# State scan of a chunked delta rule: one product for two 64-wide units of a batch in place of one product per unit

## The chip, the cores and the metric

One core of one Trainium2 chip runs the whole program. The metric is the device time of one execution in microseconds (us). Times of before are the median of 3 runs; the profile is of one further execution.

## The reference, cut to what matters

The program is a two-layer transformer block. The part that the change touches is the gated delta rule of layer 0: for each batch and head a 16x16 state is carried over 4096 tokens.

```python
def step(state, inp):
    q_t, k_t, v_t, a_t, b_t = inp
    state = a_t[..., None, None] * state
    stored = jnp.einsum('bhij,bhj->bhi', state, k_t)
    delta = b_t[..., None] * (v_t - stored)
    state = state + jnp.einsum('bhi,bhj->bhij', delta, k_t)
    o_t = jnp.einsum('bhij,bhj->bhi', state, q_t)
    return (state, o_t)
...
_, outs = jax.lax.scan(step, state0, (qT, kT, vT, aT, bT))
```

There are 2 batches, 16 heads of 16 columns, 256 columns in all, f32 throughout.

## The kernel before, in words

The recurrence is cut into chunks of 16 tokens. `build_delta_chunks` works out, for every chunk and without the state, the rows w, q, k and u that turn the recurrence into a few products per chunk, and leaves them in device memory. `build_state_scan` (lines 935 to 1222) carries the state over the 256 chunks of a batch, one after another. `build_delta_outputs` and the rest of the program follow. A barrier of all engines stands before and behind each of them, so what the scan takes longer or shorter, the program does.

The scan holds a state of 256 columns per batch as 4 units of 64 columns (4 heads each, block diagonal). A unit `u` has its 64 rows on partitions 0 to 63 (u = 0, 1) or 64 to 127 (u = 2, 3) and lies in half `k = u % 2` of the tile `state[b]` (128 x 2 x 64). A tile is 128 tokens, 8 chunks; the scan has 32 tiles, and each of its 256 steps does both batches. One step:

- Read, TensorE, line 1073: for each batch 4 products, one per unit. The weights are the unit's 32 columns of `wq` (16 tokens of w, 16 of q; 128 partitions, of which the other units' 64 are zero), the moving operand is `state[b][:, k, :]` (128 x 64), and the result goes to the 32 partitions of the unit in `read_ps[b]`.
- Solve, VectorE, line 1160: `solved = u_rows - read_ps`, 128 x 64, once per batch.
- Decay, ScalarE, line 1117: `write_ps = gamma * state`, for each batch 2 activations of 128 x 64. It waits for the state alone.
- Write, TensorE, line 1082: for each batch 4 products, one per unit, added to `write_ps`. The weights are the unit's k (16 partitions, 64 columns), the moving operand its 16 rows of `solved` (64 columns).
- State, VectorE, line 1165: `state = write_ps * block_mask`, 128 x 128, once per batch. The next step begins with it.

The order on TensorE within a step is written by hand: read of batch 0, read of batch 1, write of batch 0, write of batch 1. In chunks 1 to 4 of each tile (`TURN_AT` = 1) it also transposes w and q of the next tile (line 1058, `turn`): one 128 x 128 transpose between the reads and the writes, one behind the writes. What is turned is copied to `wq` in chunks 2 to 5 (`COPY_AT` = 2), half by ScalarE (line 1105), half by VectorE (line 1148); VectorE does it behind the state of batch 1, so it stands ahead of the solve of the next chunk. In chunk 7 VectorE also copies the next tile's decay factors (line 1143).

SyncE issues the loads of `wq_rows`, `k_rows` and `u_rows` (lines 998 to 1006), two tiles ahead; GpSimd issues the stores of `solved` (line 1039). At the start VectorE clears `u_rows`, `wq` and `state` (lines 1133 to 1136), SyncE waits for that (semaphore `cleared`), and TensorE runs 4 products with an identity as weights to prime `write_ps` (line 1091; 128 x 128 weights, 64 moving columns).

The trace has two records of a weight load and two of a matmul for each f32 product.

```python
mm = pe.matmul(read_ps[b][u * QUAD:(u + 1) * QUAD, 0:WIDTH], wq[i][:, b, u, c, :], state[b][:, k, :], ...)
...
mm = pe.matmul(write_ps[b][side_of(u), k, 0:WIDTH], k_rows[i][rows_of(u), b, c, :], solved[i][rows_of(u), b, c, :], ...)
```

Of the kernel before, what the change touches and what calls it, by code (L numbers as in the profile page):

```python
# [10 lines left out]
BATCH, SEQ, DIM = 2, 4096, 256  # L11
TOKENS = BATCH * SEQ
P = 128
HALVES = DIM // P
HEADS, HEAD = 16, 16
CHUNK = 16
# [10 lines left out]
def at(signals):  # L27

    return signals + START
# [118 lines left out]
UNITS, WIDTH = 4, 64  # L148
QUAD = P // UNITS


def unit_column(u):

    return (u % HALVES) * P + (u // HALVES) * WIDTH
# [783 lines left out]
def build_state_scan(nc, d, gamma_last):  # L938

    N = TILE_CHUNKS  # L940
    with ExitStack() as ctx:
        sb = lambda name, shape: ctx.enter_context(nc.sbuf_tensor("ss_" + name, shape, F32))
        ps = lambda name, shape: ctx.enter_context(nc.psum_tensor("ss_" + name, shape, F32))
        sem = Semaphores(nc, ctx, "ss_")
        both = range(2)
        ident = sb("ident", [P, P])
        block_mask = sb("block_mask", [P, WIDTH])
        wq_rows = [sb(f"wq_rows{i}", [P, BATCH, 2, DIM]) for i in both]
        k_rows = [sb(f"k_rows{i}", [P, BATCH, N, WIDTH]) for i in both]
        u_rows = [sb(f"u_rows{i}", [P, BATCH, N, WIDTH]) for i in both]  # L950
        solved = [sb(f"solved{i}", [P, BATCH, N, WIDTH]) for i in both]
        wq = [sb(f"wq{i}", [P, BATCH, UNITS, N, 2 * CHUNK]) for i in both]
        gammas = [sb(f"gammas{i}", [P, BATCH, HALVES, N]) for i in both]
        state = [sb(f"state{b}", [P, HALVES, WIDTH]) for b in range(BATCH)]
        turn_ps = [ps(f"turn_ps{i}", [P, HALVES, 2 * P]) for i in both]
        read_ps = [ps(f"read_ps{b}", [P, 512]) for b in range(BATCH)]
        write_ps = [ps(f"write_ps{b}", [P, HALVES, 512]) for b in range(BATCH)]
        consts, cleared = map(sem, ("consts", "cleared"))
# [18 lines left out]
        SETS = BATCH * 2  # L977
        TURN_AT, COPY_AT, TAKE_AT = 1, 2, 7

        def rows_of(u):  # L980

            return slice(u * QUAD, u * QUAD + CHUNK)

        def side_of(u):

            return slice(u // HALVES * WIDTH, (u // HALVES + 1) * WIDTH)

        sem.start()
        with nc.Block() as block:
            @block.sync  # L990
            def _(sync):
                sync.dma_start(ident[:, :], d["ident"]).then_inc(consts, 16)
                sync.dma_start(block_mask[:, :], d["block_mask"]).then_inc(consts, 16)
                sync.wait_ge(cleared, at(4))

                def load_wq(tile, i):
                    for b in range(BATCH):
                        sync.dma_start(wq_rows[i][:, b, 0, :], vw_v[b, bass.ds(tile, 1), :, DIM:2 * DIM].rearrange("a p f -> (a p) f")).then_inc(wq_in[i], 16)
                        sync.dma_start(wq_rows[i][:, b, 1, :], vw_v[b, bass.ds(tile, 1), :, 3 * DIM:4 * DIM].rearrange("a p f -> (a p) f")).then_inc(wq_in[i], 16)

                def load(tile, i):
                    for b in range(BATCH):
                        for u in range(UNITS):
                            sync.dma_start(k_rows[i][rows_of(u), b, :, :],
                                           vw_c[b, bass.ds(tile, 1), :, :, 2 * DIM + unit_column(u):2 * DIM + unit_column(u) + WIDTH].rearrange("a t c f -> (a t) c f")).then_inc(rows_in[i], 16)
                            sync.dma_start(u_rows[i][rows_of(u), b, :, :],
                                           vw_c[b, bass.ds(tile, 1), :, :, unit_column(u):unit_column(u) + WIDTH].rearrange("a t c f -> (a t) c f")).then_inc(rows_in[i], 16)

                def tile_pair(ii, left):
                    for i in both:  # L1010
                        tile = ii * 2 + i

                        for b in range(BATCH):
                            sync.wait_ge(state_written[b], at((tile + 1) * N))
                        if left > 3 + i:
                            load_wq(tile + 3, 1 - i)
                        if left > 2 + i:
                            load(tile + 2, i)

                for i in both:  # L1020
                    load_wq(i, i)
                    load(i, i)
                sync.wait_ge(turned, at(SETS))
                load_wq(2, 0)
                with sync.Fori(0, PAIR - 2) as ii:
                    tile_pair(ii, 6)
                tile_pair(PAIR - 2, 4)
                tile_pair(PAIR - 1, 2)

            @block.gpsimd  # L1030
            def _(pool):
                def store(tile, i):
                    for b in range(BATCH):
                        pool.wait_ge(u_ready[b], at((tile + 1) * N))
                        for u in range(UNITS):
                            for a in range(2):
                                lines = slice(u * QUAD + a * CHUNK, u * QUAD + (a + 1) * CHUNK)
                                to = solved_v[a][b, bass.ds(tile, 1), :, :, unit_column(u):unit_column(u) + WIDTH].rearrange("a t c f -> (a t) c f")
                                pool.dma_start(to, solved[i][lines, b, :, :]).then_inc(out_done[i], 16)  # L1039

                with pool.Fori(0, PAIR) as ii:
                    for i in both:
                        store(ii * 2 + i, i)
                for i in both:
                    pool.wait_ge(out_done[i], PAIR * STORES)

            @block.tensor
            def _(pe):
# [13 lines left out]
                def tile_pair(ii, more):  # L1062
                    for i in both:
                        tile = ii * 2 + i
                        pe.wait_ge(wq_low, at((tile + 1) * SETS))
                        pe.wait_ge(wq_high, at((tile + 1) * SETS))
                        for c in range(N):
                            turning = TURN_AT <= c < TURN_AT + SETS and (more or i == 0)
                            for b in range(BATCH):
                                pe.wait_ge(state_ready[b], at(tile * N + c + 1))  # L1070
                                for u in range(UNITS):
                                    k = u % HALVES
                                    mm = pe.matmul(read_ps[b][u * QUAD:(u + 1) * QUAD, 0:WIDTH], wq[i][:, b, u, c, :], state[b][:, k, :], start=True, stop=True, skip_group_check=True)  # L1073
                                mm.then_inc(state_read[b], 1)
                            if turning:
                                turn(tile + 1, 1 - i, ii + i, c - TURN_AT, 0)
                            for b in range(BATCH):
                                pe.wait_ge(decay_ready[b], at(tile * N + c + 1))
                                pe.wait_ge(u_ready[b], at(tile * N + c + 1))
                                for u in range(UNITS):  # L1080
                                    k = u % HALVES
                                    mm = pe.matmul(write_ps[b][side_of(u), k, 0:WIDTH], k_rows[i][rows_of(u), b, c, :], solved[i][rows_of(u), b, c, :], start=False, stop=True, skip_group_check=True)  # L1082
                                mm.then_inc(state_written[b], 1)
                            if turning:
                                turn(tile + 1, 1 - i, ii + i, c - TURN_AT, 1)
# [15 lines left out]
            def _(act):  # L1101
                def copy_turned(tile, i, n):

                    act.wait_ge(turned, at(tile * SETS + n + 1))
                    act.copy(wq[i][side_of(0), n // 2, 0:HALVES, :, n % 2 * CHUNK:(n % 2 + 1) * CHUNK],
                             turn_ps[n % 2][side_of(0), :, 0:P].rearrange("p k (c t) -> p k c t", c=N)).then_inc(wq_low, 1)

                def tile_pair(ii, more):
# [10 lines left out]
                            if COPY_AT <= c < COPY_AT + SETS and (more or i == 0):  # L1119
                                copy_turned(tile + 1, 1 - i, c - COPY_AT)  # L1120

                act.wait_ge(cleared, at(4))
                for n in range(SETS):
                    copy_turned(0, 0, n)
                act.wait_ge(primed, at(1))
# [5 lines left out]
            def _(vec):  # L1131
                for i in both:
                    vec.memset(u_rows[i][:, :, :, :], 0.0).then_inc(cleared, 1)
                    vec.memset(wq[i][:, :, :, :, :], 0.0).then_inc(cleared, 1)
                for b in range(BATCH):
                    vec.memset(state[b][:, :, :], 0.0).then_inc(state_ready[b], 1)
                vec.wait_ge(consts, at(32))
# [7 lines left out]
                def copy_turned(tile, i, n):  # L1145

                    vec.wait_ge(turned, at(tile * SETS + n + 1))
                    vec.tensor_copy(wq[i][side_of(HALVES), n // 2, HALVES:UNITS, :, n % 2 * CHUNK:(n % 2 + 1) * CHUNK],
                                    turn_ps[n % 2][side_of(HALVES), :, 0:P].rearrange("p k (c t) -> p k c t", c=N)).then_inc(wq_high, 1)

                def tile_pair(ii, more):
# [2051 lines left out]
```

## Time and profile before

| what | value |
|---|---|
| median of 3 runs | 3274.59 us (3274.35 to 3277.1) |
| the profiled execution | 3282.24 us |
| its span | 3280.6 us |
| mean granted TensorE clock of the span | 0.786 |
| TensorE busy with matmuls, share of the span | 75% |
| VectorE, ScalarE, GpSimd busy | 61%, 41%, 30% |

The profile covers the whole program; the span runs from its first to its last instruction. PE is TensorE's matmuls, PEld its weight loads, which overlap matmuls; DVE is VectorE, ACT ScalarE, POOL GpSimd. A granted clock of 1.0 is 2.4 GHz, 0.5 is 1.2 GHz. Busy time counts an instruction from its start to its end, so products that run side by side are counted once. In a timeline the first number is the start in us, the second the length of a merged group, and the bracket the idle time before it with what ended it. The profiled execution took 7.65 us more than the median of the runs.

### The profile page before, as it was taken

To read this page: it belongs to the slowest core of one execution; us is meant where nothing else is said; L and a number is where in the kernel's file an instruction comes from. 1 tells how busy PE (TensorE), PEld (TensorE's weight loads), DVE (VectorE), ACT (ScalarE), POOL (GpSimd) and SP (SyncE) were. 2 spreads that over 40 slices of the span, in tenths; PEclk is the share of its full clock that TensorE was granted. 3 is DMA by queue.
4 is the path that set the end of the run, shared out by engine and by line. 5 is a ranking of instruction groups with operands and counts; after the bars stand their busy time and mean duration, and the time that the engine had idled before them with its cause. 6 is when DMAs were issued, how large, how long until landed. Compare 5 with 4: busy or idle time off the path is not lost. (4 is left out here: it accounts for less than half of the span.)

```text
span 3280.6 us, 107549 instructions
## 1 busy us (share of the span) xinstructions
PE 2459.2 (75%) x42112; PEld 1828.4 (56%) x42112; DVE 2007.2 (61%) x5362; ACT 1330.2 (41%) x3184; POOL 975.2 (30%) x1247
## 2 busy tenths in 40 slices
PE   7988886348888884664667488888887369999990
PEld 3555554335555553554343265555566269999980
DVE  3387987945666662454821377777776765555547
ACT  4766675225666663442500144444443002222223
POOL 1222232114555551111000222221221026666650
PEclk9999997555555555877867699999998579999995
DMA  3457787774444445655389312222221612222219
GB/s 130 164 196 265 252 323 266 262 260 101 106 102 100 104 88 154 201 184 176 131 335 391 100 68 85 93 93 84 89 93 63 234 37 85 89 83 83 51 34 310
DMA packets 349685, 497.36 MB, mean 152 GB/s; under 512 B 118780, under 2 KB 268559, under 8 KB 344808
## 3 DMA queue, kind: packets, MB, share of 16 engines
q1 hardware_dynamic: 258600, 272.99, 25.6%
q0 software_dynamic: 67584, 177.02, 16.7%
q10 hardware_dynamic: 23360, 45.69, 3.7%
q8 instruction: 61, 1.00, 0.1%
q14 instruction: 80, 0.66, 0.1%
HBM read 311.68 MB, written 190.46 MB: 153 GB/s over the span
## 5 line engine op out<-in xcount | busy, mean ns | idle before, releaser
L1117 ACT ACTIVATE ss_write_ps<-ss_state,ss_gammas 128x64 f32<-128x64 f32 x1024 | 263.3, 303 | 196.2 <-DVE ss_state L1165 196.2
L2884 PE MATMUL se_up_ps<-se_xT,se_w 128*128 128x128 f32 x2176 | 266.4, 276 | 0.0
L435 PE MATMUL dc_rows_ps<-dc_weights,dc_hT 128*128 128x512 f32 x512 | 260.9, 634 | 5.9 <-ACT dc_rows L581 5.6
L2892 PE MATMUL se_y_ps<-se_w,se_aT 128*128 128x256 f32 x1088 | 257.2, 379 | 0.0
L2884 PEld LDWEIGHTS se_up_ps<-se_xT,se_w 128*128 128x128 f32 x2176 | 255.1, 193 | 0.1
L2949 DVE COPY se_w<-mx_weights 128x2048 f32 x136 | 167.2, 1231 | 142.7 <-issue 130.2
L2847 POOL DMA_INDIRECT scratch_picked<-se_y,se_give x136 | 196.9, 1448 | 70.7 <-issue 55.0
L2841 POOL DMA_INDIRECT se_xs<-scratch_h,se_take x136 | 141.3, 1039 | 240.3 <-DVE se_take L2966 229.6
L1165 DVE TENSOR_TENSOR ss_state<-ss_write_ps,ss_block_mask 128x128 f32<-128x128 f32 x512 | 129.2, 291 | 135.2 <-PE ss_write_ps L1082 135.2
L1082 PE MATMUL ss_write_ps<-ss_solved,ss_k_rows 16*64 16x64 f32 x4096 | 180.4, 322 | 38.4 <-DVE ss_solved L1160 38.4
L1039 POOL DMA_DIRECT2D scratch_solved_u<-ss_solved x256 | 135.3, 529 | 246.1 <-DVE ss_solved L1160 179.5
L2892 PEld LDWEIGHTS se_y_ps<-se_w,se_aT 128*128 128x128 f32 x1088 | 196.4, 190 | 21.1
L1082 PEld LDWEIGHTS ss_write_ps<-ss_solved,ss_k_rows 16*64 16x64 f32 x4096 | 136.4, 208 | 94.1 <-ACT ss_write_ps L1117 62.0
L1073 PE MATMUL ss_read_ps<-ss_state,ss_wq 128*32 128x64 f32 x4096 | 167.8, 314 | 26.5 <-DVE ss_state L1165 25.8
L2395 POOL TENSOR_TENSOR wa_exps<-wa_exps,wa_nears 128x192 f32<-128x192 f32 x64 | 40.4, 632 | 453.0 <-ACT wa_one L2330 453.0
L2919 ACT COPY se_xT<-se_xt_ps 128x256 f32<-128x256 f32 x136 | 50.6, 372 | 281.3 <-PE se_xt_ps L2874 281.3
L2924 ACT ACTIVATE se_aT<-se_up_ps 128x512 f32<-128x512 f32 x136 | 81.2, 597 | 196.0 <-PE se_up_ps L2884 196.0
L1073 PEld LDWEIGHTS ss_read_ps<-ss_state,ss_wq 128*32 128x32 f32 x4096 | 105.0, 150 | 80.6 <-DVE ss_state L1165 77.1
L1160 DVE TENSOR_TENSOR ss_solved<-ss_u_rows,ss_read_ps 128x64 f32<-128x64 f32 x512 | 107.3, 220 | 60.3 <-PE ss_read_ps L1073 51.8
L1039 POOL DMA_DIRECT2D scratch_solved_q<-ss_solved x256 | 135.3, 529 | 14.1 <-issue 11.0
L2197 PE MATMUL wa_wide_ps<-wa_hT,wa_w_cols 128*128 128x512 f32 x256 | 137.1, 686 | 0.0
L435 PEld LDWEIGHTS dc_rows_ps<-dc_weights,dc_hT 128*128 128x128 f32 x512 | 92.2, 201 | 80.2 <-issue 66.5
(402 smaller groups left out, 5555.4 us busy)
## 6 DMA issues: line engine op xcount, KB each, us to landing
scratch_rows<-dc_rows POOLq DMA_DIRECT2D x64, 512.0 KB, 6.1
scratch_vw<-dc_out POOLq DMA_DIRECT2D x64, 512.0 KB, 5.9
ex_w<-in_w_all SPq DMA_DIRECT2D x32, 1024.0 KB, 19.9
dc_c_rows<-scratch_rows SPq DMA_DIRECT2D x64, 384.0 KB, 5.6
w_first<-in_w_all SPq DMA_DIRECT2D x24, 1024.0 KB, 19.2
ss_wq_rows<-scratch_vw SPq DMA_DIRECT2D x128, 128.0 KB, 2.3
scratch_picked<-wa_zeros ACTq DMA_DIRECT2D x32, 512.0 KB, 3.2
cb_y<-scratch_picked SPq DMA_DIRECT2D x32, 512.0 KB, 8.4
```

The lines of the kernel that those rows point to most:

```text
L435: mm = pe.matmul(to, hT[i][:, k, :], weights[:, k, columns], start=(k == 0), stop=(k == HALVES - 1), skip_group_check=True)
L1039: pool.dma_start(to, solved[i][lines, b, :, :]).then_inc(out_done[i], 16)
L1073: mm = pe.matmul(read_ps[b][u * QUAD:(u + 1) * QUAD, 0:WIDTH], wq[i][:, b, u, c, :], state[b][:, k, :], start=True, stop=True, skip_group_ ...
L1082: mm = pe.matmul(write_ps[b][side_of(u), k, 0:WIDTH], k_rows[i][rows_of(u), b, c, :], solved[i][rows_of(u), b, c, :], start=False, stop=Tr ...
L1117: ins = act.activation(write_ps[b][:, k, 0:WIDTH], state[b][:, k, :], ACT.Copy, scale=gammas[i][:, b, k, c:c + 1])
L1165: vec.tensor_tensor(state[b][:, :, :], write_ps[b][:, :, 0:WIDTH], block_mask[:, :].unsqueeze(1).broadcast_to([P, HALVES, WIDTH]), ALU.mul ...
L2197: mm = pe.matmul(bank[:, :], w_cols[:, which, k, m * P:(m + 1) * P], moving[:, k, 0:STEP], start=(k == 0), stop=(k == HALVES - 1))
L2841: pool.indirect_dma_start(xs[i % (2 * AHEAD)][:, :], None, d["h3"], bass.IndirectOffsetOnAxis(ap=take[i % (2 * AHEAD)][:, :], axis=0), bou ...
L2847: pool.indirect_dma_start(d["picked"], bass.IndirectOffsetOnAxis(ap=give[i][:, :], axis=0), y[i][:, :], None, bounds_check=PICKS * TOKENS ...
L2884: mm = pe.matmul(up_ps[i % 2][:, c * P:(c + 1) * P], w[i % (2 * AHEAD)][:, k * DFF + c * P:k * DFF + (c + 1) * P], xT[i % 2][:, k, :], sta ...
L2892: mm = pe.matmul(y_ps[i % 2][:, 0:DIM], aT[i % 2][:, c, :], w[i % (2 * AHEAD)][:, HALVES * DFF + c * DIM:HALVES * DFF + (c + 1) * DIM], st ...
L2949: vec.tensor_copy(w[i % (2 * AHEAD)][:, :], weights[:, bass.ds(expert, 1), :].rearrange("p a f -> p (a f)")).then_inc(w_ready, 1)
```

## The change

Two units of a batch, u and u + 2, share one product.

- Read: `wq` keeps the 2 x 32 columns of units k and k + 2 next to each other, so that one product has 64 weight columns and fills 64 partitions of `read_ps`. 2 products per batch in place of 4.
- Write: the partitions of the units are put in another order (0, 2, 1, 3), so that units k and k + 2 have 64 partitions in a row. `k_rows` has 128 columns in place of 64, with the k of each unit in its own 64 columns and zeros elsewhere. One product has 64 weight partitions, 128 weight columns, 64 moving columns, and fills all 128 partitions of half k. 2 products per batch in place of 4.
- GpSimd clears both `k_rows` buffers at the start (128 x 2048 each); the loads wait for that too.

```diff
-        k_rows = [sb(f"k_rows{i}", [P, BATCH, N, WIDTH]) for i in both]
+        k_rows = [sb(f"k_rows{i}", [P, BATCH, N, HALVES * WIDTH]) for i in both]
...
-        wq = [sb(f"wq{i}", [P, BATCH, UNITS, N, 2 * CHUNK]) for i in both]
+        wq = [sb(f"wq{i}", [P, BATCH, HALVES, N, 2, 2 * CHUNK]) for i in both]
...
+        def row_of(u):
+            return (u % HALVES * 2 + u // HALVES) * QUAD
+        def pair_of(k):
+            return slice(k * 2 * QUAD, (k + 1) * 2 * QUAD)
         def rows_of(u):
-            return slice(u * QUAD, u * QUAD + CHUNK)
+            return slice(row_of(u), row_of(u) + CHUNK)
...
-                sync.wait_ge(cleared, at(4))
+                sync.wait_ge(cleared, at(6))
...
-                            sync.dma_start(k_rows[i][rows_of(u), b, :, :],
+                            sync.dma_start(k_rows[i][rows_of(u), b, :, side_of(u)],
...
+                for i in both:
+                    pool.memset(k_rows[i][:, :, :, :], 0.0).then_inc(cleared, 1)
...
-                                lines = slice(u * QUAD + a * CHUNK, u * QUAD + (a + 1) * CHUNK)
+                                lines = slice(row_of(u) + a * CHUNK, row_of(u) + (a + 1) * CHUNK)
...
-                                for u in range(UNITS):
-                                    k = u % HALVES
-                                    mm = pe.matmul(read_ps[b][u * QUAD:(u + 1) * QUAD, 0:WIDTH], wq[i][:, b, u, c, :], state[b][:, k, :], start=True, stop=True, skip_group_check=True)
+                                for k in range(HALVES):
+                                    mm = pe.matmul(read_ps[b][pair_of(k), 0:WIDTH], wq[i][:, b, k, c, :, :].rearrange("p s t -> p (s t)"), state[b][:, k, :], start=True, stop=True, skip_group_check=True)
...
-                                for u in range(UNITS):
-                                    k = u % HALVES
-                                    mm = pe.matmul(write_ps[b][side_of(u), k, 0:WIDTH], k_rows[i][rows_of(u), b, c, :], solved[i][rows_of(u), b, c, :], start=False, stop=True, skip_group_check=True)
+                                for k in range(HALVES):
+                                    mm = pe.matmul(write_ps[b][:, k, 0:WIDTH], k_rows[i][pair_of(k), b, c, :], solved[i][pair_of(k), b, c, :], start=False, stop=True, skip_group_check=True)
...
-                    act.copy(wq[i][side_of(0), n // 2, 0:HALVES, :, n % 2 * CHUNK:(n % 2 + 1) * CHUNK],
+                    act.copy(wq[i][side_of(0), n // 2, :, :, 0, n % 2 * CHUNK:(n % 2 + 1) * CHUNK],
...
-                    vec.tensor_copy(wq[i][side_of(HALVES), n // 2, HALVES:UNITS, :, n % 2 * CHUNK:(n % 2 + 1) * CHUNK],
+                    vec.tensor_copy(wq[i][side_of(HALVES), n // 2, :, :, 1, n % 2 * CHUNK:(n % 2 + 1) * CHUNK],
```

## Rows read from the trace of the kernel before

**Rows 1.** Busy time by stretch: preparation and steps of the scan.

```profile
core 0: us, PE busy (x) PEld busy (x) DVE busy (x) ACT busy (x) POOL busy (x), PEclk, DMA share, GB/s
726.00:738.50 12.50, 4.14 (x16) 3.07 (x16) 7.09 (x12) 1.17 (x4) 0.00 (x0) 0.50 0.24 68
738.50:1236.50 498.00, 432.52 (x8440) 286.47 (x8440) 298.66 (x1211) 301.08 (x1149) 262.55 (x497) 0.50 0.43 99
```

**Rows 2.** One instruction's own row: the state of line 1165, both batches.

```profile
L1165 DVE TENSOR_TENSOR ss_state<-ss_write_ps,ss_block_mask x512: 290/291/292, 744.4 to 1236.4; 128x128 f32<-128x128 f32 x171
```

**Rows 3.** Who waited for whom, 738.5 to 1236.5: us in total, times, longest.

```profile
DVE ss_state L1165 <- PE ss_write_ps L1082: 135.2, 256, 1.1
...
DVE ss_solved L1160 <- DMA ss_u_rows<-scratch_vw: 4.6, 1, 4.6
```

**Rows 4.** Timeline of one step without transposes or copies (chunk 7).

```profile
1003.80 0.50 DVE L1165 TENSOR_TENSOR ss_state<-ss_write_ps,ss_block_mask 128x128 f32<-128x128 f32 x2 [0.57 <-PE ss_write_ps L1082]
1004.13 1.03 ACT L1117 ACTIVATE ss_write_ps<-ss_state,ss_gammas 128x64 f32<-128x64 f32 x4 [0.89 <-DVE ss_state L1165]
...
1004.15 0.65 PE L1073 MATMUL ss_read_ps<-ss_state,ss_wq 128*32 128x64 f32 x16 [0.19 <-DVE ss_state L1165]
1004.66 0.44 DVE L1160 TENSOR_TENSOR ss_solved<-ss_u_rows,ss_read_ps 128x64 f32<-128x64 f32 x2 [0.35 <-PE ss_read_ps L1073]
1004.99 0.55 PEld L1082 LDWEIGHTS ss_write_ps<-ss_solved,ss_k_rows 16*64 16x64 f32 x16 [0.43 <-ACT ss_write_ps L1117]
1005.02 0.71 PE L1082 MATMUL ss_write_ps<-ss_solved,ss_k_rows 16*64 16x64 f32 x16 [0.22 <-DVE ss_solved L1160]
...
1005.58 0.51 DVE L1165 TENSOR_TENSOR ss_state<-ss_write_ps,ss_block_mask 128x128 f32<-128x128 f32 x2 [0.18 <-PE ss_write_ps L1082]
```

**Rows 5.** Timeline of one step with a transpose and a copy.

```profile
997.93 0.51 DVE L1165 TENSOR_TENSOR ss_state<-ss_write_ps,ss_block_mask 128x128 f32<-128x128 f32 x2 [0.62 <-PE ss_write_ps L1082]
...
998.41 0.66 PE L1073 MATMUL ss_read_ps<-ss_state,ss_wq 128*32 128x64 f32 x16
998.47 0.43 DVE L1148 COPY ss_wq<-ss_turn_ps 64x256 f32<-64x256 f32 x1
...
998.93 0.43 DVE L1160 TENSOR_TENSOR ss_solved<-ss_u_rows,ss_read_ps 128x64 f32<-128x64 f32 x2
...
999.04 0.45 PE L1058 MATMUL ss_turn_ps<-ss_ident,ss_wq_rows 128*128 128x128 f32 x1
...
999.42 0.70 PE L1082 MATMUL ss_write_ps<-ss_solved,ss_k_rows 16*64 16x64 f32 x16
...
999.98 0.51 DVE L1165 TENSOR_TENSOR ss_state<-ss_write_ps,ss_block_mask 128x128 f32<-128x128 f32 x2 [0.62 <-PE ss_write_ps L1082]
```

**Rows 6.** Length of one record, min/median/max ns: read, write, priming product.

```profile
L1073 PE MATMUL ss_read_ps<-ss_state,ss_wq x4096: 283/314/317, 739.1 to 1235.1; 128*32 128x64 f32 x196
...
L1082 PE MATMUL ss_write_ps<-ss_solved,ss_k_rows x4096: 309/309/365, 743.8 to 1236.0; 16*64 16x64 f32 x196
...
L1091 PE MATMUL ss_write_ps<-ss_state,ss_ident x8: 421/421/444, 732.7 to 734.2; 128*128 128x64 f32 x8
```

**Rows 7.** Timeline of the priming products: all 8 records, then the first 2.

```profile
732.71 1.94 PE L1091 MATMUL ss_write_ps<-ss_state,ss_ident 128*128 128x64 f32 x8 [19.34 <-DVE ss_state L1136]
...
732.71 0.66 PE L1091 MATMUL ss_write_ps<-ss_state,ss_ident 128*128 128x64 f32 x2 [19.34 <-DVE ss_state L1136]
```

**Rows 8.** A product of 32 rows and 128 weight columns; that stretch's clock (0.50).

```profile
1639.32 0.63 PE L1592 MATMUL tc_mg_ps<-tc_weight_of,tc_shift 32*128 32x32 f32 x2
...
1639.00:1642.00 3.00, 2.89 (x12) 2.60 (x12) 0.28 (x2) 0.00 (x0) 0.00 (x0) 0.50 0.00 0
```

**Rows 9.** Clears: VectorE's first and last large ones of 4; GpSimd's of 1024 columns.

```profile
726.15 0.91 DVE L1133 MEMSET ss_u_rows<- 128x1024 f32 x1 [14.40 <-PEq L55]
...
730.65 1.76 DVE L1134 MEMSET ss_wq<- 128x2048 f32 x1 [0.38 <-issue]
...
L2376 POOL MEMSET wa_zeros<- 128x1024 f32 x1 | 1.0, 951 | 6.4 <-POOLq L55 6.4
```

More of the change, by code:

```diff
@@ L1120, in tile_pair @@
                                 copy_turned(tile + 1, 1 - i, c - COPY_AT)
-                act.wait_ge(cleared, at(4))
+                act.wait_ge(cleared, at(6))
                 for n in range(SETS):
@@ L1133, in _ @@
                     vec.memset(u_rows[i][:, :, :, :], 0.0).then_inc(cleared, 1)
-                    vec.memset(wq[i][:, :, :, :, :], 0.0).then_inc(cleared, 1)
+                    vec.memset(wq[i][:, :, :, :, :, :], 0.0).then_inc(cleared, 1)
                 for b in range(BATCH):
```

## The prediction

> **What bounds the kernel now.** The chain that ended last, on the page, covers only the program's last stretch, so the scan has to be read from its own stretch. First the table of busy time by stretch: the steps take 498 us, at a granted clock of 0.50 throughout, and TensorE, the busiest engine, is busy 433 of them [rows 1]. That is not 433 us of work, since products run side by side and wait inside one another. Next the row of the state instruction: 512 of them, two a step, the first at 744.4 and the last at 1236.4, so 255 steps take 492 us, 1.93 us each [rows 2]. The waits say that VectorE's state instruction waits for the writes 256 times, once a step (135 us), and for a load only once, at the first tile [rows 3]. So the scan is a chain of dependent instructions, not a queue of work on one engine or of transfers.
>
> The timeline of a step without transposes shows the chain of batch 0 [rows 4]: state at 1003.80, read at 1004.15 (+0.35), solve at 1004.66 (+0.51), write at 1005.02 (+0.36), next state at 1005.58 (+0.56): 1.78 us. ScalarE's decays run beside it, all 4 done at 1005.16; batch 0 needs the first two. A step with a transpose and a copy takes 2.05 us [rows 5]: the copy sits between the state of batch 1 and the solve (solve 1.00 us behind the state in place of 0.86), and the transpose between read and write.
>
> **How TensorE spends a burst.** The read's 16 records take 0.65 us with 0.314 each, the write's 0.71 with 0.309 each [rows 4, 6]. One after another they would take 5 us: the 4 units of a batch run side by side, and a burst is 4 waves (2 batches, 2 records a product). In the read the last record begins 0.65 - 0.31 = 0.34 behind the first, so a wave follows about 0.11 behind the one before. The write, with 64 weight columns in place of 32, has nearly the same pace.
>
> With 128 weight columns the pace is another. The priming products have the same 64 moving columns, at the same clock: the first two records take 0.66 us, one 0.421, so the second begins 0.24 behind the first, and all 8 take 1.94, so the others follow every (1.94 - 0.66) / 6 = 0.213 [rows 6, 7]. Fewer rows do not help: with 32 rows, 128 weight columns and only 32 moving columns two records still take 0.63 [rows 8]. So the weight columns set the pace once they are more than the moving ones, at both halves of each product: 0.213 for 128, which makes 0.107 for 64.
>
> The Trainium skill, "TensorE: Matmul & The Clock Gate", section "LDWEIGHTS (loading the stationary operand)", also has load time go with columns alone, but gives columns / 1.2 ns, 107 ns for 128. By that figure a wave of 128 columns would keep today's pace and the sum would be about zero, a rival below; rows 7 show 213 a record for this f32 product, and the measurement decides.
>
> **The change, part by part.** The count of products halves, but so does the number side by side: a wave holds 2 where it held 4, and there are as many waves as before.
>
> *Read.* Weights of 64 columns: the pace by the above stays at 0.107, that of the moving columns; the write, which has 64 already, has a burst 0.06 longer than the read's [rows 4]. I take +0.02 for batch 0's two waves; bounds 0 and +0.04.
>
> *Write, batch 0.* Now 0.56 from first product to state [rows 4]. Of this, 0.07 is between a product's end and VectorE: the last of 16 begins 0.71 - 0.31 = 0.40 behind the first, ends at 0.71, and the state of batch 1 begins at 0.56 + 0.22 = 0.78 (0.22 being 0.51 less one state's 0.29 [rows 2, 4]). So batch 0's last product begins 0.56 - 0.31 - 0.07 = 0.18 behind the first: one wave of 0.11 and 0.07 by which the last in a wave trails. After: second wave 0.24 behind the first, 0.03 for the trailing one of two (bounds 0 and 0.09), 0.42 for the record [rows 6], 0.07: 0.76, that is +0.20 (bounds +0.17 and +0.26). That the two halves of the rows load side by side is read from the write of now, whose 16 loads in four row groups take 0.55 [rows 4].
>
> *Write, batch 1.* Its two waves follow at 0.213 each, so its state comes 0.43 behind batch 0's in place of 0.22: a lag of +0.21. By itself that lies beside batch 0's chain. But in chunks 2 to 5 VectorE's copy stands behind the state of batch 1 and ahead of the next solve, and in chunks 1 to 4 TensorE's first transpose stands behind the read of batch 1 and ahead of batch 0's write, its second behind batch 1's write and ahead of the next read. The step of rows 5 shows both queues to be on the way already: solve right behind the copy (998.47 + 0.43 = 998.90, solve at 998.93), write 0.38 behind the transpose's start. So chunks 1 to 6 pay the lag once each (the copies of 2 to 5 hit 3 to 6, the transposes 1 to 4), chunks 0 and 7 do not.
>
> *Clearing `k_rows`.* GpSimd's 128 x 1024 took 0.951 us, so two of 2048 take about 3.8; VectorE's clears, which SyncE awaits too, run from 726.15 to 732.41, and GpSimd does nothing in that stretch [rows 1, 9]. Nothing; if GpSimd were 2.5 us slower than that, its excess would show once.
>
> *The rest.* The copies into `wq` on ScalarE and VectorE move as many elements, in runs of 16 as before; solve, decay and state keep their shapes. SyncE and GpSimd issue as many transfers of the same bytes in the same order; a `k_rows` line is now written in runs of 64 columns with gaps, which is how it was read. Loads lie two tiles ahead, and the one wait for a load is that of the first tile [rows 3]; a slower step gives them more room. Nothing, bounded by a few us.
>
> **The sum.** Per tile 8 x (0.02 + 0.20) + 6 x 0.21 = 1.76 + 1.26 = 3.02 us; over 32 tiles 96.6 us. Against the profiled execution, 3282.2 + 96.6 = 3378.8; the median of the runs shown is 7.65 lower, so 3371. By the bounds: 8 x 0.17 + 1.26 = 2.62, or 8 x 0.30 + 1.26 = 3.66 a tile, 84 or 117 us: 3358 to 3392.
>
> **The rivals.**
> - *The lag is absorbed*: batch 1 runs behind batch 0 and nothing waits for it. 8 x 0.22 x 32 = 56 us, 3331. Rows 5 speak against it.
> - *The wider loads cost nothing*: a wave keeps 0.107 and a record 0.31. The trailing in a wave shrinks, 0.18 to 0.14, so up to 0.04 x 256 = 10 us are won: 3264 to 3275. Against it stand rows 7; for it, that no row shows 128 columns in two halves of the rows.
> - *Faster, since the number of products counts*: place, the two bursts of TensorE; price, half of batch 0's issue time, which ends 0.13 (half of the read's 0.34, less a wave's share) and 0.18 behind its first product, so 0.06 + 0.09 = 0.15 a step; the lag cannot fall, because VectorE's own second state sets it. 0.15 x 256 = 38 us, 3236. It decides if waves of 128 columns come closer than today's 0.11. Against it: 16 records start within 0.34 us, about 0.02 each, so starting one is not what a burst waits for. The Trainium skill, "TensorEngine Tiling (Array Packing)", section "Performance Considerations", has about 60 cycles of overhead per matmul, which would back this rival; the 0.02 us here is under half of 60 cycles at 1.2 GHz.
> - *The granted clock rises* to 2.4 GHz: the paces would halve and more than the 38 us be won. It is 0.50 from the scan's start to its end [rows 1], and no row tells of a reason for it to move.
> - *The two halves of the rows do not run side by side*: 4 records of 0.213 per batch. Write 0.24 + 0.43 + 0.42 + 0.07 = 1.16, +0.60; lag 0.85 - 0.22 = +0.63; per tile 8 x 0.62 + 6 x 0.63 = 8.7, 280 us, 3554. The four row groups of now speak against it.
>
> **How the numbers follow.** Forecast 0.74, lag absorbed 0.07, no cost 0.07, count of products 0.06, clock 0.02, halves in series 0.04. A measurement of this kernel can tell about 0.2%, 6.5 us, from no change. Faster: 0.06 + 0.02 and 0.03 of the no-cost case, 0.11; the other 0.04 of that case is within 0.2%; slower 0.85. The forecast with its bounds and the absorbed lag hold 0.81, so the range runs from 3315, some way below the absorbed lag, to 3400, a little above the upper bound.
>
> **What would show it.** In the changed profile: 8 records in each burst; a priming-like length of 0.42 for the write's record, and 0.7 to 0.8 from its first product to the state; batch 1's state 0.43 behind batch 0's; read bursts about as long as now; steps of some 2.0 us in chunks 0 and 7 and some 2.3 to 2.5 in the others; clock 0.50. A write burst of 0.71 or less would make the forecast wrong, as would solves and transposes that start no later behind the state than now.

## The result and the profile after

The changed kernel takes 3372.34 us (median of 4 runs, 3368.14 to 3382.97) against 3275.85 for the kernel before, measured beside it: ratio 1.0298, 95% interval 1.0273 to 1.0324, about 96 us slower. The profiled execution spans 3369.8 us against 3280.6.

First the row of the state instruction of the changed kernel, which answers to [rows 2].

```profile
L1174 DVE TENSOR_TENSOR ss_state<-ss_write_ps,ss_block_mask x512: 290/292/292, 737.0 to 1325.5; 128x128 f32<-128x128 f32 x171
```

255 steps take 1325.5 - 737.0 = 588.5 us, 2.31 each, where they took 492.0 and 1.93. The steps of the scan alone are 96.5 us longer, which is the whole loss of the medians. The two spans differ by 89 only, because the rest of the program took 7 us less in the profiled execution of the changed kernel (2781 against 2789 us). Over the ten profiled executions of this document that rest lies between 2777 and 2794, so the state's row is the sharper measure of a change in the scan. Busy time by stretch, clear and loads first, then the steps (columns as in [rows 1]):

```profile
core 0: us, PE busy (x) PEld busy (x) DVE busy (x) ACT busy (x) POOL busy (x), PEclk, DMA share, GB/s
718.00:731.00 13.00, 4.14 (x16) 3.07 (x16) 7.00 (x11) 1.10 (x3) 3.54 (x2) 0.50 0.24 66
731.00:1330.00 599.00, 568.71 (x4344) 428.39 (x4344) 320.05 (x1212) 301.15 (x1149) 266.80 (x505) 0.50 0.36 83
```

TensorE has about half as many records (4344 against 8440) and is busy longer, 569 us against 433, at the same granted clock of 0.50. Half the products are not half the time. The reason is in the length of a record, min/median/max in ns, of the reads and the writes (before: [rows 6]):

```profile
L1083 PE MATMUL ss_read_ps<-ss_state,ss_wq x2048: 314/314/370, 731.7 to 1324.1; 128*64 128x64 f32 x187
...
L1091 PE MATMUL ss_write_ps<-ss_solved,ss_k_rows x2048: 417/418/473, 736.2 to 1325.1; 64*128 64x64 f32 x187
```

The read's record keeps its 314 ns; the write's goes from 309 to 418, close to the 421 of the priming product, which has 128 weight columns too. Next the timeline of a step of chunk 7, without transposes or copies, as in [rows 4]:

```profile
1103.36 0.72 DVE L1174 TENSOR_TENSOR ss_state<-ss_write_ps,ss_block_mask 128x128 f32<-128x128 f32 x2 [0.75 <-PE ss_write_ps L1091]
...
1103.71 0.91 PE L1083 MATMUL ss_read_ps<-ss_state,ss_wq 128*64 128x64 f32 x8
1104.24 0.22 DVE L1169 TENSOR_TENSOR ss_solved<-ss_u_rows,ss_read_ps 128x64 f32<-128x64 f32 x1 [0.15 <-PE ss_read_ps L1083]
1104.57 0.96 PEld L1091 LDWEIGHTS ss_write_ps<-ss_solved,ss_k_rows 64*128 64x128 f32 x8
1104.60 1.12 PE L1091 MATMUL ss_write_ps<-ss_solved,ss_k_rows 64*128 64x64 f32 x8
...
1105.34 0.72 DVE L1174 TENSOR_TENSOR ss_state<-ss_write_ps,ss_block_mask 128x128 f32<-128x128 f32 x2 [0.15 <-PE ss_write_ps L1091]
```

The step takes 1.98 us, 0.20 more than in [rows 4]. From state to read it is 0.35 as before, from read to solve 0.53 in place of 0.51, from solve to write 0.36 as before, from write to state 0.74 in place of 0.56. The two states take 0.72 together where they took 0.50, so batch 1's state now begins 0.72 - 0.29 = 0.43 behind batch 0's. The read's burst is longer, 0.91 against 0.65, because its second half waits for that later state; batch 0's solve is not held by it.

The first state of that timeline begins chunk 7; the last, at 1105.34, begins chunk 0 of the next tile. VectorE's timeline over most of that tile shows who pays for the lag (chunk 2 begins at 1109.92, chunk 3 at 1112.41, chunk 6 at 1119.72):

```profile
1107.59 0.72 DVE L1174 TENSOR_TENSOR ss_state<-ss_write_ps,ss_block_mask 128x128 f32<-128x128 f32 x2 [0.73 <-PE ss_write_ps L1091]
...
1109.92 0.72 DVE L1174 TENSOR_TENSOR ss_state<-ss_write_ps,ss_block_mask 128x128 f32<-128x128 f32 x2 [0.81 <-PE ss_write_ps L1091]
1111.16 0.43 DVE L1169 TENSOR_TENSOR ss_solved<-ss_u_rows,ss_read_ps 128x64 f32<-128x64 f32 x2 [0.53 <-PE ss_read_ps L1083]
1112.41 0.72 DVE L1174 TENSOR_TENSOR ss_state<-ss_write_ps,ss_block_mask 128x128 f32<-128x128 f32 x2 [0.81 <-PE ss_write_ps L1091]
1113.15 0.43 DVE L1157 COPY ss_wq<-ss_turn_ps 64x256 f32<-64x256 f32 x1
1113.65 0.43 DVE L1169 TENSOR_TENSOR ss_solved<-ss_u_rows,ss_read_ps 128x64 f32<-128x64 f32 x2
1114.89 0.72 DVE L1174 TENSOR_TENSOR ss_state<-ss_write_ps,ss_block_mask 128x128 f32<-128x128 f32 x2 [0.81 <-PE ss_write_ps L1091]
...
1119.72 0.72 DVE L1174 TENSOR_TENSOR ss_state<-ss_write_ps,ss_block_mask 128x128 f32<-128x128 f32 x2 [0.67 <-PE ss_write_ps L1091]
1120.47 0.43 DVE L1157 COPY ss_wq<-ss_turn_ps 64x256 f32<-64x256 f32 x1
1120.93 0.35 DVE L1169 TENSOR_TENSOR ss_solved<-ss_u_rows,ss_read_ps 128x64 f32<-128x64 f32 x2
1122.03 0.72 DVE L1174 TENSOR_TENSOR ss_state<-ss_write_ps,ss_block_mask 128x128 f32<-128x128 f32 x2 [0.74 <-PE ss_write_ps L1091]
...
1124.00 0.72 DVE L1174 TENSOR_TENSOR ss_state<-ss_write_ps,ss_block_mask 128x128 f32<-128x128 f32 x2 [0.15 <-PE ss_write_ps L1091]
```

Chunk 1 takes 2.33 us, chunks 2 and 3 2.49 and 2.48, chunk 6 2.31, chunk 7 1.97. The solve comes 1.24 behind the state in chunk 2, which has no copy ahead of it, and 1.24 in chunk 3, which has one. TensorE's timeline tells the two chunks 3 and 6 apart:

```profile
1112.72 0.47 PE L1069 MATMUL ss_turn_ps<-ss_ident,ss_wq_rows 128*128 128x128 f32 x1
1113.12 0.70 PE L1083 MATMUL ss_read_ps<-ss_state,ss_wq 128*64 128x64 f32 x8
...
1120.07 0.91 PE L1083 MATMUL ss_read_ps<-ss_state,ss_wq 128*64 128x64 f32 x8
```

In chunk 3 the read stands behind the transpose and begins 0.71 behind the state in place of 0.35; the solve follows the read by 0.53, as in chunk 7. The copy, done at 1113.58, is not what holds it. In chunk 6, with no transpose ahead of it, the read begins 0.35 behind the state, but the solve comes 0.86 behind the read: the copy ends at 1120.90 and the solve follows 0.03 later. The kernel before has the same order in its chunk 2: no copy, and yet the solve comes 1.00 behind the state, as in [rows 5], and waits for the read.

```profile
993.85 0.50 DVE L1165 TENSOR_TENSOR ss_state<-ss_write_ps,ss_block_mask 128x128 f32<-128x128 f32 x2 [0.61 <-PE ss_write_ps L1082]
994.85 0.43 DVE L1160 TENSOR_TENSOR ss_solved<-ss_u_rows,ss_read_ps 128x64 f32<-128x64 f32 x2 [0.49 <-PE ss_read_ps L1073]
```

Chunk 0 between the two timelines takes 2.25, against 1.87 in the kernel before. Its solve there, then here:

```profile
991.04 0.39 DVE L1160 TENSOR_TENSOR ss_solved<-ss_u_rows,ss_read_ps 128x64 f32<-128x64 f32 x2 [0.44 <-PE ss_read_ps L1073]
```

```profile
1106.50 0.36 DVE L1169 TENSOR_TENSOR ss_solved<-ss_u_rows,ss_read_ps 128x64 f32<-128x64 f32 x2 [0.44 <-PE ss_read_ps L1083]
```

In both it begins 0.44 behind the end of batch 1's state, where chunk 7 of the changed kernel has 0.15. A state of batch 1 that comes 0.21 later then holds batch 0 as well, without a transpose or a copy. This is so in every second tile, on average 2.24 against 1.87; in the others chunk 0 takes 1.99 against 1.79. The loops of the engines run over pairs of tiles, and this chunk begins a pair; that the turn of the loop makes the 0.44 is not shown.

The mean of the steps by chunk, 0 to 7, worked out from the starts of all states: 1.83, 1.91, 2.03, 2.04, 2.04, 1.91, 1.91, 1.77 before, 2.11, 2.33, 2.47, 2.47, 2.47, 2.33, 2.30, 1.97 after.

The clears at the start, in the timeline of that stretch (before: [rows 9]):

```profile
718.51 3.54 POOL L1041 MEMSET ss_k_rows<- 128x2048 f32 x2 [11.12 <-POOLq L55]
718.79 0.91 DVE L1142 MEMSET ss_u_rows<- 128x1024 f32 x1 [13.88 <-PEq L55]
...
723.29 1.76 DVE L1143 MEMSET ss_wq<- 128x2048 f32 x1 [0.38 <-issue]
```

GpSimd is done at 722.05, VectorE at 725.05: the new clears cost nothing.

### The profile page after: what moved, and what is told of

Same layout as the page of the kernel before. It is cut to its first block and busy times, and to the rows that moved or that the text cites. A ratio compares the mean times of both kernels' runs of the same rounds, so it can differ in the third digit from the quotient of the medians.

```text
span 3369.8 us, 99359 instructions
## 1 busy us (share of the span) xinstructions
PE 2591.2 (77%) x38016; PEld 1968.4 (58%) x38016; DVE 2028.7 (60%) x5362; ACT 1331.8 (40%) x3184; POOL 979.9 (29%) x1249
## 5 line engine op out<-in xcount | busy, mean ns | idle before, releaser
L1091 PE MATMUL ss_write_ps<-ss_solved,ss_k_rows 64*128 64x64 f32 x2048 | 286.7, 429 | 24.3 <-DVE ss_solved L1169 24.3
L1091 PEld LDWEIGHTS ss_write_ps<-ss_solved,ss_k_rows 64*128 64x128 f32 x2048 | 242.6, 317 | 72.3 <-issue 64.7
L1174 DVE TENSOR_TENSOR ss_state<-ss_write_ps,ss_block_mask 128x128 f32<-128x128 f32 x512 | 149.4, 292 | 205.9 <-PE ss_write_ps L1091 170.8
L1083 PE MATMUL ss_read_ps<-ss_state,ss_wq 128*64 128x64 f32 x2048 | 204.5, 334 | 1.4 <-DVE ss_wq L1157 0.7
L1083 PEld LDWEIGHTS ss_read_ps<-ss_state,ss_wq 128*64 128x64 f32 x2048 | 140.5, 209 | 64.8 <-issue 29.0
```

Of the source, the lines that this page charges most:

```text
L1083: mm = pe.matmul(read_ps[b][pair_of(k), 0:WIDTH], wq[i][:, b, k, c, :, :].rearrange("p s t -> p (s t)"), state[b][:, k, :], start=True, st ...
L1091: mm = pe.matmul(write_ps[b][:, k, 0:WIDTH], k_rows[i][pair_of(k), b, c, :], solved[i][pair_of(k), b, c, :], start=False, stop=True, skip_ ...
L1174: vec.tensor_tensor(state[b][:, :, :], write_ps[b][:, :, 0:WIDTH], block_mask[:, :].unsqueeze(1).broadcast_to([P, HALVES, WIDTH]), ALU.mul ...
```

## The experiments

The theory to test: a wave of products side by side comes no faster than its weight columns load, so the 128 columns of the write, not the pairing or the count, make the loss; and the lag that this gives batch 1 reaches the path through what is queued behind it. Every ratio below is to the kernel before, run beside it on the same chip. The first three edits are shown against the changed kernel.

**Reads alone changed.** The writes and `k_rows` as before, in the new order of units.

```diff
-                                for k in range(HALVES):
-                                    mm = pe.matmul(write_ps[b][:, k, 0:WIDTH], k_rows[i][pair_of(k), b, c, :], solved[i][pair_of(k), b, c, :], ...)
+                                for u in range(UNITS):
+                                    mm = pe.matmul(write_ps[b][side_of(u), u % HALVES, 0:WIDTH], k_rows[i][rows_of(u), b, c, :], solved[i][rows_of(u), b, c, :], ...)
```

> Theory: a burst's pace is set by the weight columns once they pass the moving ones. The reads alone then have 64 weight columns beside 64 moving ones and lose only the trailing start of a second wave, 0.02 to 0.04 us a step: 5 to 10 us over the kernel before, 3281 to 3286. Rival 1, the loss lies in the pairing (half as many products side by side, more rows in each), whatever their columns: the reads carry about half of it, 3320 to 3330. Rival 2, the count of products matters and the reads gain: 3255 to 3265.

Measured: 3284.35 us against 3277.81, ratio 1.0021 (1.0007 to 1.0035), 6.5 us slower; by the state's row (739.9 to 1237.6) the steps take 497.7 us, 5.7 more than before. Half as many read products win nothing; both rivals fall.

**Writes alone changed.** The reads as 4 products of 32 weight columns.

```diff
-                                for k in range(HALVES):
-                                    mm = pe.matmul(read_ps[b][pair_of(k), 0:WIDTH], wq[i][:, b, k, c, :, :].rearrange("p s t -> p (s t)"), state[b][:, k, :], ...)
+                                for u in range(UNITS):
+                                    mm = pe.matmul(read_ps[b][row_of(u):row_of(u) + QUAD, 0:WIDTH], wq[i][:, b, u % HALVES, c, u // HALVES, :], state[b][:, u % HALVES, :], ...)
```

> Theory: the writes alone, with 128 weight columns, carry nearly all: 86 to 92 us over the kernel before, 3362 to 3368, a write record of 0.42 us and batch 1's state 0.43 behind batch 0's. Rival 1 (pairing): about half, 3320 to 3330. Rival 2 (the reads gain by their smaller count): over 3380.

Measured: 3366.75 us, ratio 1.0266 (1.0245 to 1.0287), 88.9 us slower. The two halves, 6.5 and 88.9, make 95.4, against the change's 96.5; in the steps they are 5.7 and 90.2 (742.8 to 1325.0). The write's own record:

```profile
L1091 PE MATMUL ss_write_ps<-ss_solved,ss_k_rows x2048: 417/418/473, 742.1 to 1324.5; 64*128 64x64 f32 x187
```

**The write with half the count but 64 weight columns.**

```diff
-                                    mm = pe.matmul(write_ps[b][:, k, 0:WIDTH], k_rows[i][pair_of(k), b, c, :], solved[i][pair_of(k), b, c, :], ...)
+                                    mm = pe.matmul(write_ps[b][k * WIDTH:(k + 1) * WIDTH, k, 0:WIDTH], k_rows[i][:, b, c, k * WIDTH:(k + 1) * WIDTH], solved[i][:, b, c, :], ...)
```

> As the changed kernel, with half as many products in reads and writes, but a write product takes all 128 rows and 64 weight columns, and fills 64 partitions of its half; this leaves out the writes of two units of four and adds foreign ones to the others. Theory (columns): the write's pace and record length return to those of before, 0.107 and 0.31 us, the lag to 0.21; what is left is the reads' 5 to 10 us less some ns of trailing in the write: 3274 to 3286. Rival 1 (pairing, more rows in a product): no better than the changed kernel, 3370 or more.

Measured: 3277.52 us against 3277.81, ratio 0.9999 (0.9989 to 1.0009). All of the loss is gone, though the count stays halved and a product has more rows (128) than in the change. The record rows and the state's, in the views of one tile:

```profile
L1091 PE MATMUL ss_write_ps<-ss_solved,ss_k_rows x2048: 313/315/370, 733.2 to 1227.3; 128*64 128x64 f32 x187
...
L1174 DVE TENSOR_TENSOR ss_state<-ss_write_ps,ss_block_mask x512: 290/291/292, 733.7 to 1227.6; 128x128 f32<-128x128 f32 x171
```

The write's record is 315 again and the 255 steps take 493.9 us, 1.9 more than before. A product of this run differs from one of the change in more than its weight columns: it fills 64 partitions in place of 128, and two that run side by side share the rows instead of dividing them. So it could be that the change's two products, which share their 128 columns, are served one after another. [rows 7] speaks against that: there one record of 128 columns took 0.213 with none beside it, so two in series would take 0.43 a wave and 0.85 for the two waves of a batch, where the change's lag is 0.43. The partitions filled are as many as the weight columns in every product here, so no run tells these two apart.

**Both kernels without the transposes and copies in the loop.** The edit, the same in both (the loads of `wq_rows` behind the first go too, and the reads take the cleared `wq[1]`):

```diff
-                            turning = TURN_AT <= c < TURN_AT + SETS and (more or i == 0)
+                            turning = False
...
-                            if COPY_AT <= c < COPY_AT + SETS and (more or i == 0):
+                            if False:
```

The kernel before:

> The kernel before without the transposes, the copies into wq and the loads of wq_rows inside the loop; all reads take a zeroed wq, so w and q are left out. It is the base for the next run. All chunks should take the time of chunk 7 (1.77 us; chunk 0 1.83): 32 x (1.83 + 7 x 1.77) = 455 us in place of 492, 37 less: 3239.

The changed kernel:

> The changed kernel without the same parts. Theory: the lag of batch 1 reaches batch 0 only through the transposes and copies queued behind it, so without them a step loses 0.20 to 0.22 us (chunk 7 now: 1.97 against 1.77): chunks at 1.97, chunk 0 at 2.1, 32 x (2.1 + 7 x 1.97) = 508 us, 51 to 56 over the run without turns of the kernel before, 3290 to 3295. Rival (the whole 0.38 a step is on batch 0's own chain and the lag hides): 97 over it, 3336. Rival (turns make all of it): no difference, 3239.

Measured: 3231.54 us (ratio 0.9859, 0.9836 to 0.9881) and 3289.29 us (ratio 1.0034, 1.0021 to 1.0047), 57.8 apart. The state's row of the first, then of the second:

```profile
L1163 DVE TENSOR_TENSOR ss_state<-ss_write_ps,ss_block_mask x512: 290/291/292, 738.2 to 1190.8; 128x128 f32<-128x128 f32 x171
```

```profile
L1172 DVE TENSOR_TENSOR ss_state<-ss_write_ps,ss_block_mask x512: 290/292/292, 740.2 to 1246.6; 128x128 f32<-128x128 f32 x171
```

The steps take 452.6 and 506.4 us, 53.8 apart. The first run came out lower than its forecast of 3239; its steps are 39.4 us shorter than before where 37 were expected, and the rest lies outside the steps, within the spread of 17 us given above. Chunks 1 to 7 take 1.77 and 1.97 on average: with nothing queued behind batch 1, its lag hides, and the 0.20 is the loss of batch 0's own chain. Only chunk 0 of every second tile grows by more (1.87 and 2.25). The other 96.5 - 53.8 = 42.7 us come by the transposes and copies; both rivals fall.

**The changed kernel with VectorE's copies behind the solves.**

```diff
                                 vec.tensor_tensor(solved[i][:, b, c, :], u_rows[i][:, b, c, :], read_ps[b][:, 0:WIDTH], ALU.subtract).then_inc(u_ready[b], 1)
+                            if COPY_AT <= c < COPY_AT + SETS and (more or i == 0):
+                                copy_turned(tile + 1, 1 - i, c - COPY_AT)
...
-                            if COPY_AT <= c < COPY_AT + SETS and (more or i == 0):
-                                copy_turned(tile + 1, 1 - i, c - COPY_AT)
```

> The changed kernel with VectorE's copies of turned w and q moved from behind the states to behind the solves of the same chunk. In the changed kernel's steps the solve of chunks 2 to 5 comes 1.24 us behind the state whether a copy stands ahead of it (3 to 5) or not (2), so the transpose ahead of the read holds these and the copy holds chunk 6 alone. Theory: chunk 6 falls from 2.30 to 1.97, 32 x 0.33 = 10.6 us less than the changed kernel, 3361 to 3363. Rival (the prediction's reading that the copies hold chunks 3 to 6): 4 x 0.2 to 0.33 x 32 = 26 to 42 us less, 3330 to 3347.

Measured: 3361.13 us, ratio 1.0254 (1.0234 to 1.0273). The steps take 577.8 us (739.0 to 1316.8), 10.7 less than in the changed kernel. The theory's time holds and the rival falls. Chunk 6 in VectorE's timeline of this run:

```profile
1005.68 0.72 DVE L1176 TENSOR_TENSOR ss_state<-ss_write_ps,ss_block_mask 128x128 f32<-128x128 f32 x2 [0.21 <-PE ss_write_ps L1091]
...
1006.55 0.22 DVE L1169 TENSOR_TENSOR ss_solved<-ss_u_rows,ss_read_ps 128x64 f32<-128x64 f32 x1 [0.16 <-PE ss_read_ps L1083]
...
1007.65 0.72 DVE L1176 TENSOR_TENSOR ss_state<-ss_write_ps,ss_block_mask 128x128 f32<-128x128 f32 x2 [0.45 <-PE ss_write_ps L1091]
```

1.97 us in place of 2.31, like chunk 7. Only there did the copy hold anything.

**Two attempts at a kernel faster than both**, on the kernel before. The first swaps the two waits ahead of a write; the second moves VectorE's copies as above as well.

```diff
-                                pe.wait_ge(decay_ready[b], at(tile * N + c + 1))
                                 pe.wait_ge(u_ready[b], at(tile * N + c + 1))
+                                pe.wait_ge(decay_ready[b], at(tile * N + c + 1))
```

> The kernel before with the two waits ahead of a write in the other order: first for the solve, then for the decay. In its steps the write's first weight load starts 0.12 us behind the end of the solve, the read's only 0.05 behind the end of the state, although the decay is long done. Theory: the wait for the solve is met first by a separate instruction and the load then carries the wait for the decay; swapped, the load carries the solve's and starts 0.05 to 0.08 earlier in the chunks that no transpose holds (0, 5, 6, 7): 4 x 0.05 to 0.08 x 32 = 6 to 10 us less, 3267 to 3272. Rival (two waits cost the same in either order): no change.

Measured: 3269.48 us against 3278.92, ratio 0.9975 (0.9960 to 0.9989), 9.4 us faster; the steps take 485.4 us, 6.6 less than before. Chunk 6 in its timeline:

```profile
1011.93 0.51 DVE L1165 TENSOR_TENSOR ss_state<-ss_write_ps,ss_block_mask 128x128 f32<-128x128 f32 x2 [0.40 <-PE ss_write_ps L1082]
...
1012.93 0.35 DVE L1160 TENSOR_TENSOR ss_solved<-ss_u_rows,ss_read_ps 128x64 f32<-128x64 f32 x2
1013.20 0.51 PEld L1082 LDWEIGHTS ss_write_ps<-ss_solved,ss_k_rows 16*64 16x64 f32 x14 [0.51 <-DVE ss_solved L1160]
```

The first load of the write comes 0.27 behind the start of the solve, where it came 0.33 behind in [rows 4] (0.34 in chunk 6 of that kernel), and the load is now released by the solve, where there it was put down to ScalarE. Chunks 5, 6 and 7 are 0.08 to 0.09 shorter than before on average, chunk 1 is 0.06 longer.

> The kernel before with the waits swapped and VectorE's copies behind the solves. The copy holds chunk 6 alone, by 1.91 - 1.77 = 0.14 us: 4.5 us less by itself, 10 to 15 less with the swap, 3263 to 3268. Rival (copy costs nothing in the kernel before): as the run with the waits swapped.

Measured: 3269.72 us, ratio 0.9975 (0.9961 to 0.9988), no better than the swap alone. This is above the range of 3263 to 3268, and its rival holds by the time. The state's rows of the first and the second give 485.4 and 483.2 us for the steps, so moving the copies wins 2.2, too little for the medians to show.

```profile
L1165 DVE TENSOR_TENSOR ss_state<-ss_write_ps,ss_block_mask x512: 291/292/292, 742.4 to 1227.8; 128x128 f32<-128x128 f32 x171
```

```profile
L1167 DVE TENSOR_TENSOR ss_state<-ss_write_ps,ss_block_mask x512: 280/292/293, 740.9 to 1224.1; 128x128 f32<-128x128 f32 x171
```

Chunk 6 did fall as expected, from 1.83 to 1.69 on average, but chunk 5 rose from 1.82 to 1.91. Its copy and the state behind it in the second run:

```profile
1008.92 0.43 DVE L1148 COPY ss_wq<-ss_turn_ps 64x256 f32<-64x256 f32 x1
1009.38 0.49 DVE L1167 TENSOR_TENSOR ss_state<-ss_write_ps,ss_block_mask 128x128 f32<-128x128 f32 x2
```

The copy now stands ahead of the state; it ends at 1009.35 and the state follows 0.03 later, so there it holds the state in place of the next solve.

## Why the prediction came out as it did

- *The pace by weight columns.* Shown. It was read from one burst of priming products; the write's record came to 418 ns (0.42 forecast), the lag of batch 1 to 0.43, and the write with 64 columns took the whole loss back. The Trainium skill's "TensorE: Matmul & The Clock Gate", section "LDWEIGHTS (loading the stationary operand)", has load time depend on columns and not on rows. The trace agrees: a load record of 64 columns has a median of 227 ns with 128 rows (the read of the changed kernel) and 222 with 16 (the write before), one of 128 columns 330 with 64 rows (the write of the changed kernel) and 333 with 128 (the priming). The Trainium skill's figure there, columns / 1.2 ns, does not hold for these f32 products: by it a wave of 128 columns would have kept its pace.
- *Two halves of the rows side by side.* Held: with the loads in series the kernel would have taken some 3554 us.
- *Batch 0's chain, 0.02 + 0.20 a step.* The chunk of rows 4 grew by 0.02 at the read and 0.18 at the write, 0.20 in all, and the pair without transposes and copies shows the same 0.20. The write's term was 0.02 too large, and the part that was mis-sized is its last one: 0.07 was taken from a write's end to the state, and in chunk 7 of the changed kernel the state begins 0.04 behind the end of batch 0's last record.
- *The lag, +0.21, in six chunks of eight.* The size and the six chunks held, but the step that named the payers was in part wrong. It had VectorE's copies hold chunks 3 to 6; in 3 to 5 the solve waits for the read, which the transpose behind the last writes holds, and the copy hides; it holds chunk 6 alone, as moving it showed (10.7 us less in the steps, 11.2 by the medians, where four chunks would have given 26 to 42). The prediction read the copy's hold from rows 5, but the kernel before already spoke against it: in its chunk 2, without a copy, the solve comes as late as in rows 5. The sum took the lag once per chunk, so it did not matter which queue carried it.
- *Chunks 0 and 7 as plain steps.* Chunk 7 held (1.77 to 1.97). Chunk 0 failed in every second tile: there it grew by 0.37 in place of 0.22, and in the other tiles by 0.20. Its solve begins 0.44 behind the end of batch 1's state in both kernels, so the lag reaches it there, and no transpose or copy carries it, as it stays in the runs without them; what makes the 0.44 stays open.
- *Read bursts about as long as now.* Wrong for plain steps: 0.91 against 0.65. The second half of the burst waits for batch 1's state, which delays nothing of batch 0.
- *The clears.* Hidden as forecast: 3.54 us on GpSimd, done 3.0 ahead of VectorE.
- *The rivals.* The count of products as the price fell with the reads alone (+6.5 us at half the count), the free loads with the write's record, the absorbed lag with the steps by chunk (chunk 7 and every second chunk 0 absorb it; chunks 1 to 6 do so only without transposes and copies), a rise of the clock with the table of busy time (0.50).

The sum was 96.6 us; the scan's steps grew by 96.5 and the medians by 96.5. That it agrees so closely is luck: the write was 0.02 a step too dear, about 5 us over 256 steps, and two terms that were too small made it up, chunk 0 by about 3 us and the lag of chunks 1 to 6, 0.22 a chunk in place of 0.21, by about 2.

## What to carry to other kernels

Products that already run side by side on TensorE cost a wave, not a product: merging them halves how many run at once as well. Before padding weights with zeros to merge, compare weight columns with moving columns: beside 64 moving columns, waves of 32 (read) or 64 (write) weight columns came about 0.11 us apart in the kernel before, and waves of 128 come 0.21 apart in the changed one. No run varied the moving columns of the scan. Where two chains are interleaved, look for what is queued behind the second one: 43 of the 96 us came by that way. And before naming the queue that holds a chunk, find a chunk without it: chunk 2, with no copy, was held as long as chunk 3.

## What the runs showed that was not expected

The order of two waits ahead of a product matters. Written decay first, then solve, the load came 0.33 us behind the start of the solve; written the other way round 0.27, and the kernel of before gained 9.4 us, the one edit here that makes it faster than both. The wait that ends last belongs first in the source here; that a separate instruction meets the other wait was the theory of that run, and the trace's change of releaser, from ScalarE to the solve, fits it.
